# Six buffers instead of four for transposed attention probabilities, with the instruction lists of four engines reordered

## The diff under test

The buffer `pbuf` grows from six to eight parts, `probT` from four slots to six, and the copy of head n waits for the weighing two pairs earlier than the slot's last user allowed before. The lists of TensorE, ScalarE and VectorE are new, FIRST and LAST among them; the repeated list of GpSimd is the same. No arithmetic is added or left out. The core of the diff (FIRST and LAST are cut):

```diff
-        pbuf = sb("pbuf", [P, 6, NT, TOKENS])
+        pbuf = sb("pbuf", [P, 8, NT, TOKENS])
         prob = pbuf[:, 0:2, :, :]
-        probT = pbuf[:, 2:6, :, :]
+        probT = pbuf[:, 2:8, :, :]
...
-            "pe": ("mx4-1 ht2-1 mx5-1 hs2-1 ht3-1 m9a-1 hw0-1 ht4-1 hs3-1 hw1-1 ht5-1 m9b-1 m13-1 m15a-1 ht6-1 "
-                   "hs4-1 ht7-1 hw2-1 hw3-1 m15b-1 ht8-1 hs5-1 ht9-1 m18a-1 hw4-1 ht10-1 m18b-1 ht11-1 k3 hw5-1 "
-                   "hr-1 m23a-1 hb-1 k5 o2a o2b m22-1 m23b-1 k5b k11 k11b f3 k9 f50 f51 q3 f52 f53 q5 q5b m3 f11a "
+            "pe": ("mx4-1 ht2-1 mx5-1 hs2-1 ht3-1 hw0-1 m9a-1 ht4-1 hs3-1 hw1-1 ht5-1 m13-1 m9b-1 ht6-1 hs4-1 "
+                   "m15a-1 ht7-1 hw2-1 hw3-1 ht8-1 m15b-1 hs5-1 ht9-1 m18a-1 hw4-1 ht10-1 m18b-1 ht11-1 k3 hw5-1 "
+                   "hr-1 m23a-1 hb-1 k5 o2a o2b m22-1 m23b-1 k5b k11 k11b f3 k9 f50 f51 q3 f52 f53 q5 m3 q5b f11a "
                    "f11b f13a m5 f13b mx0 q9 mx1 hs0 mx2 m12 ht0 hs1 ht1 mx3").split(),
-            "act": ("hc2-1 ma4-1 mh2-1 hc3-1 ma5-1 he4-1 he5-1 m10a-1 md0-1 hc4-1 mh3-1 mh4-1 mh5-1 hc5-1 hg0-1 "
-                    "he6-1 he7-1 m10b-1 hc6-1 md1-1 md2-1 hc7-1 he8-1 he9-1 hc8-1 md3-1 hg1-1 hc9-1 he10-1 he11-1 "
-                    "hc10-1 hc11-1 m21a-1 k4 m21b-1 hg2-1 k7 k8 k12a k12b k10 f50 f51 q4 f52 f53 k10c f9a f9b m4 q7 "
-                    "w8 m7 q8 w9 ma0 q10 ma1 q10c he0 he1 m12 hc0 mh0 ma2 hc1 he2 ma3 he3 mh1").split(),
+            "act": ("mh0-1 mh1-1 hc2-1 ma4-1 ma5-1 mh2-1 hc3-1 he4-1 he5-1 mh3-1 m10a-1 mh4-1 hc4-1 mh5-1 hg0-1 "
+                    "hc5-1 he6-1 he7-1 md0-1 m10b-1 hc6-1 md1-1 hc7-1 he8-1 he9-1 md2-1 hc8-1 hg1-1 md3-1 hc9-1 "
+                    "he10-1 he11-1 hc10-1 hc11-1 m21a-1 k4 m21b-1 hg2-1 k7 k8 k12a k12b k10 k10c f50 f51 q4 f52 f53 "
+                    "f9a m4 f9b q7 m7 q8 w8 ma0 q10 w9 ma1 q10c he0 he1 m12 ma2 hc0 hc1 he2 ma3 he3").split(),
...
-                    "m11b-1 m17c-1 m17a-1 ms3-1 m17b-1 hx5-1 m19a-1 m19b-1 m20a-1 m20b-1 hd-1 hm-1 m0 k0 hu0-1 "
-                    "hu1-1 hu2-1 k6 o3 m22-1 f0 m24-1 q0 k7 k6b k8 f2 f4 f2s q2 k10 f50 m2 f51 f6 f6b f52 f53 f7 "
-                    "f10a f7b q6 f10b f12a q6b w5 q7 f12b").split(),
...
+                    "m17a-1 m11b-1 m17c-1 ms3-1 m17b-1 hx5-1 m19a-1 m19b-1 m20a-1 m20b-1 hd-1 hm-1 hu0-1 hu1-1 "
+                    "hu2-1 m0 k6 k0 o3 m22-1 f0 m24-1 q0 k7 k6b k8 f2 q2 f4 k10 m2 f50 f2s f51 f6 f52 f6b f53 f7 "
                     "f10a f7b q6 f10b f12a q6b w5 q7 f12b").split(),
...
-                                             probT[:, h % 4, j, :], start=(j == 0), stop=(j == NT - 1))
+                                             probT[:, h % 6, j, :], start=(j == 0), stop=(j == NT - 1))
...
-                    if n >= 4:
-                        act.wait_ge(*at(o_psum, b, n // 2 - 1))
-                    act.activation(probT[:, n % 4, :, :], C2[:, :].rearrange("p (j t) -> p j t", j=NT),
+                    if n >= 6:
+                        act.wait_ge(*at(o_psum, b, n // 2 - 2))
+                    act.activation(probT[:, n % 6, :, :], C2[:, :].rearrange("p (j t) -> p j t", j=NT),
                                    ACT.Copy).then_inc(probT_ready[0], 1)
```

More of the change, by code:

```diff
@@ L409, in decoder_layer @@
         FIRST = {
-            "pe": ("m3 k3 m5 mx0 mx1 k5 m12 mx2 mx3 mx4 mx5 k5b m9a m13 m9b m15a k9 m15b w3 m18a m18b m23a m23b m22 "
+            "pe": ("m3 m5 mx0 mx1 mx2 m12 k3 k5 mx3 k5b m9a mx4 mx5 m13 m9b w3 m15a m15b m18a m18b k9 m23a m23b m22 "
                    "k11 k11b q3 q5 q5b q9").split(),
-            "act": ("m4 m7 k4 ma0 ma1 m12 ma2 mh0 ma3 mh1 ma4 mh2 ma5 w0 m10a mh3 w1 mh4 k7 md0 w2 mh5 md1 k8 md2 "
-                    "m10b k10 md3 m21a m21b q4 k10c k12a q7 q8 k12b q10 q10c w7").split(),
@@ L414, in decoder_layer @@
[L414 to L417, removed]
+            "act": ("m4 m7 ma0 ma1 k4 mh0 ma2 m12 mh1 w0 ma3 k7 mh2 w1 ma4 mh3 ma5 mh4 mh5 w2 k8 md0 m10a md1 m10b "
+                    "md2 md3 m21a m21b k12a k10 q4 k10c q7 q8 w7 k12b q10 q10c").split(),
@@ L418, in decoder_layer @@
+            "dve": ("m0 m2 m6 k0 mn2 mn3 mn4 mn5 mn6 k2 mn7 mn8 mn9 mn10 mn11 mn12 mn13 mn14 mn15 m7a m7b m7c mi0 "
+                    "m8a m8b k6 mi1 k6b m16 m8c k7 mi2 m10a m10b m10c mi3 k8 wf mi4 m14 mi5 ms0 ms1 m11a m17c ms2 "
+                    "m11b ms3 m17a m17b m19a m20a w3 m19b m20b w4 k10 m22 m24 q0 q2 q6 q6b q7 q8 q10").split(),
+            "pool": ("m1 m3 k1 k6 k7 mp0 mp1 mc0 mp2 mp3 mc1 m21 m22 q2 q1 q6 q7").split(),
         }
         LAST = {
[5 rows of a table removed]
-                   "hw5@7 hr@7 hb@7 f13b@6 o2a@7 o2b@7 f3@7 f50@7 f51@7 f52@7 f53@7 f11a@7 f11b@7 f13a@7 f13b@7").split(),
[5 rows of a table removed]
-                    "hc10@7 hg1@7 hc11@7 hg2@7 f50@7 f51@7 f52@7 f53@7 f9a@7 f9b@7").split(),
[7 rows of a table removed]
-                    "f51@7 f6@7 f52@7 f6b@7 f53@7 f7@7 f7b@7 f10a@7 f10b@7 f12a@7 f12b@7 f14@7").split(),
[7 rows of a table removed]
-                     "f1@6 k7@7 q6@7 q2@7 q7@7 f1@7").split(),
[5 rows of a table added]
+                   "hr@7 hb@7 f13a@6 f13b@6 o2a@7 o2b@7 f3@7 f50@7 f51@7 f52@7 f53@7 f11a@7 f11b@7 f13a@7 f13b@7").split(),
[5 rows of a table added]
+                    "hc9@7 he11@7 hc10@7 hg1@7 hc11@7 hg2@7 f50@7 f51@7 f52@7 f53@7 f9a@7 f9b@7").split(),
[7 rows of a table added]
+                    "f51@7 f6@7 f6b@7 f52@7 f53@7 f7@7 f7b@7 f10a@7 f10b@7 f12a@7 f12b@7 f14@7").split(),
[7 rows of a table added]
+                     "q2@7 k7@7 q1@7 q6@7 q7@7 f1@7").split(),
```

## The computation

```python
x = x + _L0_attn_ref(_layernorm(x), ...)      # mixer
# cross-attention; all normalizations have their own gains
q = layernorm(layernorm(x, vid_g, vid_b) @ Wq, q_g, q_b)
k = layernorm(kv_in @ Wk, k_g, k_b)
v = kv_in @ Wv
sim = jnp.einsum('bhid,bhjd->bhij', q * scale, k)
attn = jax.nn.softmax(sim, axis=-1)
out = jnp.einsum('bhij,bhjd->bhid', attn, v)
x = x + out @ Wo + bo
# feed-forward, ternary weights, 8-bit activations
h = square(relu(bitlinear(x, w_gate))) * bitlinear(x, w_up)
x = x + bitlinear(h, w_down)
```

## The kernel as it stood

| | before |
|---|---|
| median of three runs | 677.45 us |
| profiled execution, own time | 678.06 us |
| span of the profile | 676.3 us |
| TensorE matmul busy | 592.5 us (88%) |
| VectorE busy | 508.8 us (75%) |
| ScalarE busy | 403.2 us (60%) |
| GpSimd busy | 161.9 us (24%) |
| chain that ended last | TensorE 54%, VectorE 25%, issue 11% |

### Profiler output for the unedited kernel

One profiled execution on the slowest core, in us unless ns is written; L12 is line 12 of the kernel. 1 busy time (PEld: TensorE's weight loads), 2 busy tenths in 40 slices (PEclk: granted clock), 3 DMA queues, 4 the chain that ended last, 5 costly groups with the idle time before them and its releaser, 6 DMA issues.

```text
span 676.3 us, 10609 instructions
## 1 busy us (share of the span) xinstructions
PE 592.5 (88%) x3554; PEld 412.1 (61%) x3554; DVE 508.8 (75%) x1309; ACT 403.2 (60%) x987; POOL 161.9 (24%) x172
## 2 busy tenths in 40 slices
PE   2958599998999899998999999998999989997854
PEld 2655467756766667756766667656776656755532
DVE  3874798688976888688966998688966978466345
ACT  1542588177943788177943788087844787158703
POOL 3064205210251205310242006300351002520000
PEclk9969799999999999999999999999999999998987
DMA  8800030001200030001200020002010020000000
GB/s 314 303 1 32 1 125 1 1 1 38 105 1 0 1 142 1 1 0 44 98 1 1 16 96 32 1 2 73 37 32 1 16 94 1 1 1 0 2 16 16
DMA packets 13542, 27.97 MB, mean 41 GB/s; under 512 B 1136, under 2 KB 9904, under 8 KB 12464
## 3 DMA queue, kind: packets, MB, share of 16 engines
q1 hardware_dynamic: 13488, 27.29, 11.3%
HBM read 25.09 MB, written 2.20 MB: 40 GB/s over the span
## 4 chain that ended last, share of the span: by engine, by line
PE 54%; DVE 25%; issue 11%; ACT 4%; POOL 4%; DMA 1%; SPq 0%; DVEq 0%; POOLq 0%; ACTq 0%
PE bank L653 7%; PE bank L848 6%; PE bank L863 6%; PE bank L877 5%; PE bank L907 5%; PE bank L744 4%; PE bank L702 3%; PE bank L767 3%; PE bank L680 3%; DVE negmax L1465 3%; DVE hmax L1540 3%; PE bank L645 2%; DVE hid L1533 2%; PE bank L936 2%; DVE q_stats L1236 1%
## 5 line engine op out<-in xcount | busy, mean ns | idle before, releaser
L573 POOL TENSOR_TENSOR decay<-decay,cb 128x512 f32<-128x512 f32 x32 | 52.5, 1659 | 189.0 <-DVE cb L1347 188.9
L1127 ACT ACTIVATE pbuf<-bank,negmax 128x256 f32<-128x256 f32 x192 | 88.8, 478 | 10.9 <-DVE negmax L1465 8.5
L1465 DVE TENSOR_REDUCE negmax<-bank 128x4 f32<-128x1024 f32 x48 | 58.6, 1221 | 21.3 <-PE bank L848 20.0
L1065 ACT ACTIVATE qbuf<-bank,k_shift,k_rstd 128x512 f32<-128x512 f32 x16 | 12.4, 776 | 101.1 <-DVE k_shift L1247 101.1
L1137 ACT ACTIVATE pbuf<-bank 128x512 f32<-128x512 f32 x96 | 57.6, 600 | 16.9 <-PE bank L863 16.3
L863 PE MATMUL bank<-ident,pbuf 128*128 128x128 f32 x384 | 61.7, 283 | 6.0 <-ACT pbuf L1127 2.8
L1307 DVE SCALAR_TENSOR_TENSOR conv<-bank,cols,conv 128x255 f32<-128x255 f32 (+1 forms) x144 | 60.5, 474 | 3.2 <-ACT conv L1002 3.1
L863 PEld LDWEIGHTS bank<-ident,pbuf 128*128 128x128 f32 x384 | 41.6, 142 | 30.8 <-issue 18.1
L848 PE MATMUL bank<-kT,qT 64*128 64x256 f32 x384 | 54.4, 402 | 0.7 <-ACT pbuf L1127 0.3
L680 PE MATMUL bank<-xnT,w_in 128*128 128x256 f32 x192 | 51.8, 405 | 0.0
L877 PE MATMUL bank<-pbuf,vals 128*64 128x256 f32 x384 | 49.9, 388 | 1.6 <-ACT pbuf L1137 1.5
(11 more groups left out here) (203 smaller groups left out, 1269.8 us busy)
## 6 DMA issues: line engine op xcount, KB each, us to landing
dta_all<-dta_scratch SPq DMA_DIRECT2D x8, 1024.0 KB, 4.7
head_all<-head_scratch SPq DMA_DIRECT2D x8, 512.0 KB, 5.6
x_sb<-in_x SPq DMA_DIRECT2D x8, 256.0 KB, 4.4
c_sb<-in_ctx SPq DMA_DIRECT2D x8, 256.0 KB, 6.0
out<-y_out SPq DMA_DIRECT2D x8, 256.0 KB, 2.2
w_in<-in_in_proj_t SPq DMA_DIRECT2D x1, 1288.0 KB, 6.9
pbuf<-in_w_gate_t SPq DMA_DIRECT2D x1, 1024.0 KB, 13.8
hbuf<-in_w_up_t SPq DMA_DIRECT2D x1, 1024.0 KB, 13.7
```

The lines of the kernel that those rows point to most:

```text
L573: pool.tensor_tensor(segment(decay, u), segment(decay, u), cb[:, 2 * c * P:(2 * c + 1) * P][:, None, :].to_broadcast([P, 4, P]), ALU.mult) ...
L1127: last = act.activation(prob[:, n % 2, t, :], score_banks(b, n // 2)[:, n % 2, t * TOKENS:(t + 1) * TOKENS], ACT.Exp, bias=negmax[:, n, t: ...
L1465: dve.tensor_reduce(negmax[:, 2 * p:2 * p + 2, :], score_banks(b, p)[:, :, :].rearrange("p h (t j) -> p h t j", t=NT), op=ALU.max, axis=AX ...
```

## A guess before measuring

It took TensorE's own instruction stream to bound the repeated turns. Seven turns at 0.3 us won each gave 2 us, 677.45 - 2 = 675.4 us; it predicted 675.3 us, 669 to 680 us in 8 cases of 10.

## On the chip

Change in run time: +1.0%.

The changed kernel takes 684.55 us (median of four runs, 683.39 to 685.70) against 677.23 us before; the ratio is 1.0100 with a 95% interval of 1.0082 to 1.0119. It is slower by about 7 us. In the groups of runs further down the kernel before has medians of 678.21 to 678.86 us; against these the loss is 5.7 to 6.3 us. The profiled execution has a span of 683.0 us against 676.3 us, so 6.7 us of the loss can be looked for in the two traces.

A forecast was written before the change was run, and what follows sets the result against it.

The forecast's parts named there:

- TensorE's own stream bounds the turns: Repeated turns: TensorE's instruction stream is the bound; waits that matter are 2.9 us of 74 us, at most about 20 us to win.
- The two slots take no wait away: Copies of transposed probabilities: two added slots remove no wait that bites; 16.3 of 16.9 us waited for transposes of the same head.
- TensorE's wait for dta: Repeated turns: TensorE's longest wait stays, since the same five softplus steps still follow the maxima of pair 0.
- In the feed-forward 0.3 us of a turn is won: Feed-forward of each turn: net 0.3 us won out of 1.7 us of hid and hbuf waits, 7 x 0.3 = 2 us.
- a normalization (xn) moved ahead: Feed-forward: VectorE's 0.73 us of xn moves before the first hid product; the fourth pair of matmuls starts some 0.2 us sooner.
- the late relu: Feed-forward on ScalarE: k10c, 1.00 us, moves before the relus; first relu 0.35 us late, scaling of hid freed by up to 1 us.
- the strongest way to the other side: Every turn: the first relu's 0.35 us passes into TensorE's third pair of matmuls, 2.5 us in all, 680 us; slower had 0.22.
- Nothing certain at the two ends: Start and drain of the kernel: their lists are new too, but nothing certain was counted there.
- The range, 669 to 680 us: Whole kernel: time expected within 669 to 680 us in 8 cases of 10.

## Afterwards

### Why the prediction was wrong

The forecast was 675.3 us, 2 us faster; measured were 684.55 us, 7.3 us slower than the runs of before beside it (677.23 us) and 5.7 to 6.3 us slower than the larger groups of runs of before (678.21 to 678.86 us).

**The main cause.** The new order of work costs time at the two ends of the kernel, which run once: of 6.7 us between the two profiled spans, 2.6 us are lost ahead of the first maxima of batch 0 and 2.6 us in the drain of batches 6 and 7 (1.2 and 1.4 us), and only 1.3 us in the six repeated turns between. By comparison with the other traces about half of the 6.7 us is order itself, and half goes with TensorE's clock, which in the changed kernel was halved where the chain of work ran through TensorE:

- Start, order, about 1 us. The taps of the convolution's last two blocks are late by two lists. TensorE's new list puts their projections at 31 instead of 25 us. ScalarE's new list puts the key scaling (ScalarE sat idle for 3.6 us for its shift) and a 2.1 us weight sum ahead of them. With the new start lists and no half-clock stretch on those projections the last tap starts at 34.7 to 34.8 us instead of 31.8 us, and the first maxima come at 87.5 to 87.7 us instead of 86.6 us. With the projections put back to 24 us and ScalarE's list kept, the last tap still started at 34.4 us, so ScalarE's list is enough to hold it; ScalarE's list put back alone wasn't run. Run alone, the new start costs 2.1 us (ratio 1.0034, 1.0018 to 1.0050). The Trainium skill, in "PSUM — Partial Sum Buffer", section "Engine vs sequencer instructions", says that the queues of ScalarE and VectorE are strict first in, first out; by that rule a ready tap can't pass a waiting scaling, and the trace agrees, with the taps at 31.47 and 32.22 us although their projections ran at 24 us.
- Drain, order, 1.0 to 1.2 us. With the new lists TensorE comes to its scores sooner than ScalarE's exponentials have freed the bank, and waits 2.7 instead of 0.3 us for them; the transposes of head 8 stand behind the last scores and start 2.4 us later. With this part of the lists put back in the changed kernel the stretch fell from 63.2 to 62.1 us, and every trace with the new lists there has 63.0 to 63.4 us, every one with the old 62.0 to 62.3 us. The kernel with that part put back took 682.77 us; of that gain only 1.1 us is this stretch.
- Turns, order, 0.2 us each, in every trace with the new turn list (75.8 us) and in none with the old (75.6 us). In each trace one to three turns are longer, up to 77.0 us at full clock; why stays open.
- Clock, 1.6 and 1.4 us. With the same start lists, traces had the first maxima at 87.5 to 87.7 us, 89.2 and 92.0 us; the changed kernel's is the second, and in it TensorE ran those late projections at half clock (granted clock 0.51 from 30.0 to 33.4 us), which put the last tap at 36.3 us. The heads of batch 7 took 36.3 to 36.5 us with the new drain and no half-clock stretch, and 39.0 us in the changed kernel with two of them, against 37.6 us with the one of the kernel before. In these heads the new order by itself loses nothing that the traces show.

That the clock's share isn't fixed by the lists alone is shown by one kernel (the changed one with the old turns) whose ten runs fell into two groups, 679.61 to 680.09 us at a mean granted clock of 0.974 or more and 682.03 to 683.79 us at 0.972 or less. The changed kernel's four runs had 0.964 to 0.968. So the clock's share can't be assigned to one entry of a list. In "TensorE: Matmul & The Clock Gate", section "What's actually happening", the Trainium skill says that the chip's observation of TensorE runs freely and doesn't begin anew with the kernel. The two groups of this one program are what one would expect by that, but no run here shows it by itself.

Point by point:

- *TensorE's own stream bounds the turns; its waits are 2.9 us of 74 us.* Right. They are 3.2 us after, and the turns moved by 0.2 us.
- *The two slots take no wait away.* Right for the turns: alone they gave 678.79 us against 678.21 us, ratio 1.0011 (0.9995 to 1.0026). In the drain there is one wait that only the new list with four slots shows, 1.4 us of copies of probabilities waiting for a weighing; with six slots it is gone.
- *TensorE's wait for dta, a product of VectorE in the mixer, stays.* Right, 1.2 us in both.
- *In the feed-forward 0.3 us of a turn is won: a normalization (xn) moved ahead gives 0.2 us, the late relu costs little.* Wrong in sign. The first relu came 0.4 us late (expected: 0.35 us, from two copies of keys moved ahead of it on ScalarE), and the third pair of matmuls 59.0 us into the turn instead of 58.5 us. That the number fits is partly luck: a step of VectorE (xh), moved ahead of the copy that the first gate matmul needs, made that matmul 0.3 us late already, and the forecast didn't have it. Some 0.2 us is won back, and a turn is 0.2 us longer. A turn that loses by the late relu is what the forecast named as the strongest way to the other side; it put that at 2.5 us in all, and the turns lost 1.3 us.
- *Nothing certain at the two ends.* This is the step that failed. It was entered as zero, and the ends brought 5.2 of 6.7 us. Both lists were in the diff, and so was the place of the weight sum and the key scaling ahead of the last taps; neither was read against the trace. Above all the start has what the turns lack, engines that wait on one another (TensorE busy for 11.77 of 20 us from 60 to 80 us before), so that a changed order goes through to the end.
- *The range, 669 to 680 us,* left no room for a loss at the ends, nor for the clock: ten runs of one program spanned 4.2 us.

### What to carry to other kernels

In a software-pipelined kernel read the start and the drain of a reordered list as carefully as the repeated turn: what was lost in the start here wasn't won back, even with a bound engine in the turns behind (with the new start alone the first maxima came 1.1 us late and the trace ended 1.7 us later). On an engine that works its list in order, look twice before you put a step with a late input (here 3.6 us of idle time), or a long one that nobody waits for (here 2.1 us), ahead of a short one at the head of a chain. And before adding buffers look at what ended the waits of the copies into them: where it was their input and not the buffer's last reader, as here, more buffers change nothing.

### What the runs showed of the hardware

The granted clock of TensorE was halved for stretches of 3.4 us and more not only where it stood still: ahead of the stretch at 624.0 us of the changed kernel it had been busy for 1.64 of 3.50 us, and its longest wait for another engine there was 1.9 us. Yet in the kernel with the two projections moved it was busy for 1.64 of 3.40 us (616.9 to 620.3 us), with the same wait for an exponential in it (1.8 us), and the clock stayed full behind it. Such kernels had one half-clock stretch in the heads of batch 7, two or none, and the same work followed their number, 36.3 to 36.6 us for none, 37.5 to 37.7 us for one, 39.0 to 39.4 us for two with six slots. Ten runs of one program spanned 4.2 us (679.61 to 683.79 us), and the same start lists had the first maxima anywhere from 87.5 to 92.0 us in five traces. So one profile of each kernel can differ by as much as the parts of this change that it was to weigh.
